# Gelu through Tanh, with its polynomial on GpSimd

## The diff under test

ScalarE now evicts the inner units with Identity (scale and bias as before). GpSimd makes w = v (c1 v^2 + c0) in three steps, ScalarE takes Tanh of a pair of tiles in place (a new letter, C), and GpSimd makes v (1 + tanh w), with the scale halved, before the two steps of the split, which stay. The two buffers for w lie in the halves of xt_high and xt_low that hold the chunks of the other core's tokens. The split goes from 3 to 7 steps per tile, in pairs of tiles, and the whole list is new.

```diff
+GELU_IN, GELU_CUBE = (2.0 / math.pi) ** 0.5, 0.044715
 ORDER = """
...
-    "h": [("split", f, m, step) for f in range(QCHUNKS) for m in range(HT) for step in range(3)],
+    "h": [("split", f, m + b, step) for f in range(QCHUNKS) for m in range(0, HT, 2) for steps in ((0, 1, 2), (3, 4, 5, 6))
+          for b in range(2) for step in steps],
+    "C": [("tanh", f, m) for f in range(QCHUNKS) for m in range(0, HT, 2)],
...
+        bent = [xt[:, QCHUNKS:].rearrange("p c k t -> p (c k t)").bitcast(F32).rearrange("p (b c) -> p b c", b=2)
+                for xt in (xt_high, xt_low)]
...
-                    last = act.activation(hid[:, (m + b) % (HT // 2), :], ps[:, RING_BANKS[place % 2] + b, :], ACT.Gelu,
+                    last = act.activation(hid[:, (m + b) % (HT // 2), :], ps[:, RING_BANKS[place % 2] + b, :],
+                                          ACT.Identity,
                                           bias=b1_col[:, m + b:m + b + 1], scale=gelu_scale[:, m + b:m + b + 1])
...
+            def tanh_of(f, m):
+
+                act.wait_ge(bent_ok, HT * f + m + 2)
+                val = bent[m // 2 % 2]
+                act.activation(val, val, ACT.Tanh).then_inc(tanh_ok, 1)
...
-                dve.tensor_scalar(hid_inverse[:, :], hid_inverse[:, :], TOP, None, ALU.mult).then_inc(scales_ok, 1)
+                dve.tensor_scalar(hid_inverse[:, :], hid_inverse[:, :], TOP / 2, None, ALU.mult).then_inc(scales_ok, 1)
...
-                val = hid[:, m % (HT // 2), :]
+                val, w = hid[:, m % (HT // 2), :], bent[m // 2 % 2][:, m % 2, :]
                 if step == 0:
-                    pool.wait_ge(ring_taken, HID_DONE[f, m | 1])
-                    at_least(pool, ring_taken, Y_DONE[f - 1] if f else 0)
-                    link(pool.tensor_tensor(val, val, hid_inverse[:, m:m + 1].to_broadcast([P, CHUNK]), ALU.mult))
+                    if m % 2 == 0:
+                        pool.wait_ge(ring_taken, HID_DONE[f, m | 1])
+                        at_least(pool, hid_ok, HT * f + m - 2)
+                        at_least(pool, ring_taken, Y_DONE[f - 1] if f else 0)
+                    link(pool.tensor_tensor(w, val, val, ALU.mult))
                 elif step == 1:
+                    link(pool.tensor_scalar(w, w, GELU_IN * GELU_CUBE, GELU_IN, ALU.mult, ALU.add))
+                elif step == 2:
+                    pool.tensor_tensor(w, w, val, ALU.mult).then_inc(bent_ok, 1)
+                elif step == 3:
+                    pool.wait_ge(tanh_ok, HT // 2 * f + m // 2 + 1)
+                    link(pool.tensor_scalar(w, w, 1.0, hid_inverse[:, m:m + 1], ALU.add, ALU.mult))
+                elif step == 4:
+                    link(pool.tensor_tensor(val, val, w, ALU.mult))
+                elif step == 5:
                     link(convert(hid_high[:, m, :], val))
                 else:
                     pool.tensor_tensor(hid_low[:, m, :], val, hid_high[:, m, :], ALU.subtract).then_inc(hid_ok, 1)
```

More of the change, by code:

```diff
@@ L6 @@
+import math
 import struct
@@ L91 @@
 ORDER = """
[L92 to L124, removed]
+0B8M1rWon2nGt7nMntt3r4tzWipnniUt5njGtMjnttrwpiwKWinjnjue6eeEetpfntwtZMnEfteiijjFereWqnnttnFtntEfeqii
@@ new lines @@
+jEjmFfmqmeeeFmQEfmmeEv%sFqvfmmmvF&vmmvsmqmvmmvqmm#kvmmvvmgmmvvmmvTvmmmvvmmXgm%mlmmlmmAmXm#mkllmRmmll
+TmXmmPmXmlmmlmmAm%XmXmkPmmXXmmPTXmmXmPamXm&lmmlmmXmPkmXmmXPTXmmmXPmXmXmPmdmAmXamAdm%mcXPXmmXPmXmXmSm
+XXmmPkmm#XmHmmHmmlmmhhlXhmmPTmXmkhmHmham&HmXmPTmXmmPhmCmXX#dmPhkmmXmXmPhThhhamdXmXmPmmXmXmXmmXmPmXmX
+mPkmhhXmmPm%amXXmPTXhmSXhhmmXmPhXhmhXhmmPmdXmXCmPmXmam%hHhhmmHkm&#XmmPdhmmXmXmPhmmXmhXhPTXmhSXmXmmPk
+ammXhmHdmmHTmXm&hm%PhXmhmXmPXmmhX#mPmmXXmkPammXXhmCmPTmXXhmmPmhXmmPmdXXmmPmSahXmdXmhmPXkm&hXmmhPXmhm
@@ new lines @@
+XmPmmXXmPaT%hmdXmXmmPm#mXmXmPkmmXmXPmXmhmXPTmamhhXShhXmmhX&mPdmmXmCPmhXXmmPkmXmm%XPhTmXhhammHmmHhhmm
+kX#mPmmXmhXmPmdXmPTmXmmXPmXhmmaymmySXmmykmmymXmPTmXmmXPmdX%mmymmy&mXmmPmXmXkm#PmmymmaymXmdmPmhbmXXmm
+PXmkhXhmhmPXmmHmmHmXmSPaTmmXXmPhhTmXmmXmCdkPmXmXh%mPmmXhh&mPmamXXmPmdmXhm#hXmXmXmmhPTXm&XmmPXmhhhXmm
+PmkhamXhXmPhmXShmXmhPTmXmdXmPmXmmCkhhhPmXmHammHd#mmhXmPmmhX%mXmmXPTXmkmmXhhhPhXhmmXhmP&ammXhXmPmXmhm
+%PXmXmPTmXhmmk#XPmmXSXmXmCmdXmm&HmmaHmXmmPXmhhmhhmXPdTmhXmXmPmmhXmPkmaXmhXhmPThhSXmmXmPmX%XmdmPmmXmP
@@ L125 @@
+ah#mhkXmXmPmmXhXhCmmdPmXmPhTmmXmPahmXmXmPXmmmXPSk&XmdXmPTXmhmhmXPmmaXhXmPmXmmXmXkmdmXPmmX#O&XXmmPPaT
+XmXmmPSmXhmXPmhmXdmPXmmXmPmhaX%my#mdkmymmXPTXmXmmPmmX&XmmPXmmmXkPmXmyyTmXamymmymmXPXmmXmPmXmymm%ykSX
+mXmPTmXmdmXPamXmXmmPmmXXmmPmmdXmXkPXmmPaTXXSOmXmPXmmXmbPmX&mXPXmdmPmaXXmmPmmdXXkSPTPPOaJdXXJSJXXJOXX
+JJXXPPPPaJdJ
 """
@@ L383, in build @@
         signs_ok, sums_ok, scales_ok, sign2_ok = sem("signs_ok"), sem("sums_ok"), sem("scales_ok"), sem("sign2_ok")
+        bent_ok, tanh_ok = sem("bent_ok"), sem("tanh_ok")
         hid_ok, y_taken, base_ok = sem("hid_ok"), sem("y_taken"), sem("base_ok")
@@ L974, in _ @@
                     gelus(args[0], args[1], args[2] - 1)
+                elif kind == "tanh":
+                    tanh_of(*args)
                 elif kind == "y" and args[-1] == 1:
```

## What the kernel has to compute

```python
xn  = layernorm(x)                       # x: 4 x 2048 x 256, 16 heads of 16
q, k, v = heads(xn @ Wq + bq), heads(xn @ Wk + bk), heads(xn @ Wv + bv)
att = softmax((q @ k.T + bias_table[clip(i - j + 2047, 0, 498)]) / (16 * temperature))
a   = merge(att @ v) @ Wp + bp
h   = gelu(xn @ (alpha1 * sign(w1)).T + b1, approximate=False)   # 1024 inner units
f   = h @ (alpha2 * sign(w2)).T + b2
out = x + a + f
```

## The kernel as it stood

| what | before |
|---|---|
| median of 3 runs | 417.99 us (417.69 to 471.09) |
| profiled execution | 418.57 us, span 416.8 us on the slowest core |
| TensorE busy | 402.9 us (97%) |
| VectorE busy | 371.4 us (89%) |
| ScalarE busy | 336.5 us (81%) |
| GpSimd busy | 198.9 us (48%) |
| chain that ended last | PE 84%, DVE 7%, ACT 2%, POOL 2% |

### Its profile

The page is one execution under the profiler, slowest core; times in us unless marked ns, Lnnn a source line. Parts: engine busy times, 40 slices in busy tenths (PEclk is TensorE's granted clock), DMA queues, the critical chain, the costliest instruction groups (busy, mean ns, idle before and its releaser), DMA issues.

```text
span 416.8 us, 8806 instructions; the slowest of 8 cores (413.9 to 416.8 us)
## 1 busy us (share of the span) xinstructions
PE 402.9 (97%) x3159; PEld 152.9 (37%) x3159; DVE 371.4 (89%) x783; ACT 336.5 (81%) x390; POOL 198.9 (48%) x278
## 2 busy tenths in 40 slices
PE   8799989999999999999999999999999999999996
PEld 8674532333332323332243332332323232532353
DVE  5868878999999999999999999999999999898634
ACT  1786646888989999999877888999998978788870
POOL 8854503133776656544220259665355362274220
PEclk9899988999999999999999999999999999999999
DMA  7723162623022402231313050225223231400002
GB/s 191 201 79 113 24 110 35 119 54 91 0 40 83 100 18 40 79 102 36 85 40 80 1 115 7 55 65 81 40 53 82 41 80 20 101 2 18 0 2 101
DMA packets 22517, 26.91 MB, mean 65 GB/s; under 512 B 5270, under 2 KB 15194, under 8 KB 22474
## 3 DMA queue, kind: packets, MB, share of 16 engines
q1 hardware_dynamic: 22474, 26.35, 27.3%
HBM read 18.72 MB, written 1.20 MB: 48 GB/s over the span
## 4 chain that ended last, share of the span: by engine, by line
PE 84%; DVE 7%; ACT 2%; POOL 2%; issue 2%; DMA 2%; SPq 1%; ACTq 0%; POOLq 0%; DVEq 0%
PE ps L690 28%; PE ps L643 20%; PE ps L664 13%; PE ps L592 4%; DVE peaks L1107 4%; PE ps L674 2%; PE ps L759 2%; PE ps L620 2%; PE ps L779 2%; PE ps L760 2%; PE ps L743 2%; PE ps L702 1%; PE ps L584 1%; PE ps L744 1%; DMA k_stack<-k_part 1%
## 5 line engine op out<-in xcount | busy, mean ns | idle before, releaser
L1107 DVE TENSOR_REDUCE peaks<-ps 128x1 f32<-128x512 f32 x448 | 282.6, 683 | 14.2 <-PE ps L643 11.3
L896 ACT ACTIVATE exps<-ps 128x1024 f32<-128x1024 f32 x256 | 249.8, 1023 | 23.3 <-PE ps L664 16.6
L643 PE MATMUL ps<-k_stack,q_stack 48*128 48x512 f16 x512 | 137.8, 385 | 1.7 <-DMA k_stack<-k_part 0.6
L690 PE MATMUL ps<-exps,v_ones 128*32 128x512 f32 x1024 | 135.8, 604 | 0.0
L664 PE MATMUL ps<-q_stack,k_stack 50*128 50x512 f16 x512 | 112.6, 382 | 2.0 <-ACT exps L896 1.4
L643 PEld LDWEIGHTS ps<-k_stack,q_stack 48*128 48x128 f16 x512 | 37.1, 93 | 115.8 <-DVE peaks L1107 84.4
L1362 POOL TENSOR_SCALAR peak_rest<-peak 128x4 f32<-128x4 f32 x32 | 7.1, 221 | 120.5 <-DVE peak L1112 90.4
L1104 DVE CUSTOM_DVE_ANT_0 ps<-ps,bias_max 128x512 f32<-128x512 f32 x64 | 42.8, 715 | 1.0 <-PE ps L643 0.9
L664 PEld LDWEIGHTS ps<-q_stack,k_stack 50*128 50x128 f16 x512 | 26.1, 94 | 38.1 <-ACT exps L896 26.1
L690 PEld LDWEIGHTS ps<-exps,v_ones 128*32 128x32 f32 x1024 | 20.4, 108 | 40.8 <-issue 36.6
L1248 POOL TENSOR_TENSOR early<-early,zero_col 128x512 f16<-128x512 f32 x16 | 16.6, 1040 | 21.3 <-DVE x_in L1132 14.9
(11 more groups left out here) (170 smaller groups left out, 449.6 us busy)
## 6 DMA issues: line engine op xcount, KB each, us to landing
bias_max<-bias_dram SPq DMA_DIRECT2D x16, 640.0 KB, 4.8
bias_exp<-bias_dram SPq DMA_DIRECT2D x32, 80.0 KB, 2.9
x_in<-in_x SPq DMA_DIRECT2D x4, 512.0 KB, 7.9
q_stack<-q_part SPq DMA_DIRECT2D x30, 64.0 KB, 2.4
k_stack<-k_part SPq DMA_DIRECT2D x30, 64.0 KB, 2.3
k_stack<-k_part SPq DMA_DIRECT2D x34, 32.0 KB, 2.0
q_stack<-q_part SPq DMA_DIRECT2D x34, 32.0 KB, 2.0
hid_parts<-in_w1t SPq DMA_DIRECT2D x1, 1024.0 KB, 12.2
```

Source lines behind the costliest of these rows:

```text
L643: pe.matmul(ps[:, max_slot(place), :], q_stack[rows, n % SLOTS, queries], k_stack[rows, n % SLOTS, pair * CHUNK:(pair + 1) * CHUNK], start ...
L690: last = pe.matmul(ps[g * VCOLS:(g + 1) * VCOLS, ATT_BANK, :], v_ones[:, key_tile, n, :], exps[:, tile % RING, :], start=quad == 0, stop=q ...
L896: act.activation(exps[:, at:at + len(tiles), :], ps[:, bank:bank + len(tiles), :], ACT.Exp, scale=scale_of_exps).then_inc(ring_taken, 1)
L1107: dve.tensor_reduce(into, src, AX.X, ALU.max).then_inc(unit_done, 1)
```

## On the chip

Change in run time: +0.45%.

| | kernel before | changed kernel |
|---|---|---|
| median | 417.79 us (20 runs) | 419.79 us (20 runs) |
| ratio | | 1.0045, 95% interval 1.0031 to 1.0060 |
| spans of the eight cores, profiled run | 413.9 to 416.8 us | 410.6 to 418.2 us |
| TensorE's mean granted clock by core | 0.988 to 0.991 | 0.980 to 0.996 |
| ScalarE busy | 336.5 us | 326.3 us |

The change is 0.45% slower. 414.5 us and a gain were forecast. Both kernels have a few runs far above the rest, which the ratio leaves out.

The account below looks back on a forecast made before the run. From about 100 to 350 us the exchange between VectorE's reductions and TensorE's scores was taken as the bound. About half of ScalarE's 7.2 us net was to reach the end: 418.0 - 3.5 = 414.5 us, range 409.5 to 419.5 us.

Parts of the forecast that it names:

- ScalarE's freed time: ScalarE, third in line: 15.4 us of table loads go, about 8.2 us of Tanh come, 7.2 us net, about half at the end.
- shorter last stretch: After the rounds: exponentials run earlier and shorten the end, where VectorE and ScalarE have about 9 us of slack each.
- 3.5 us forecast for the rounds: Whole gain at the end, about half of ScalarE's 7.2 us net, expected by a shorter last stretch: 418.0 to 414.5 us.
- its new work: GpSimd's added products and two-step tensor_scalars per inner unit: 100 us more, 199 to about 299 us, mostly off the path.
- GpSimd late with the peaks: Rival: near-full GpSimd makes TensorE wait, 0.5 us lost in each of 16 rounds, 422.5 us; no separate chance given.

## Looking back

### Why the prediction was wrong

**The outcome.** The kernel became 0.45% slower (1.0045, 1.0031 to 1.0060), 419.79 us where 414.5 was forecast. The main cause is the new order of the setup, not the Tanh form. It issues the load of 640 KB of bias rows right ahead of a load of keys at about 35 us. TensorE then waits for those keys, 2.0 us or more on six of eight cores, and on these its clock falls to half for 3.4 to 10.2 us. With that one load issued at about 22 us instead, and nothing else changed, the kernel took 415.06 us against 417.1 of before (0.9956); with the whole setup in the old order 414.81 us (0.9935). The kernel before with the new setup took 423.77 us (1.0153).

**The step that failed: the setup got no term.** The sum began at 100 us. It took the new list as an arrangement of GpSimd's steps, and the part ahead of 100 us as unchanged. The diff had the new list in full. It differs from the old one from its first letter on, and both the place of the bias load and the swap of the two 1 MB weight loads could be read from it. TensorE was busy for only 51.79 of the first 60 us before, and the granted clock was 0.96 there and 0.93 from 60 to 100 us: this was the stretch with waits, and the only one ahead of the last 5 us in which the clock was not full. That is where a new order can do harm, and the forecast gave it no term.

**The size of that step.** Core by core, two terms add up to nearly all of it: the wait for the keys and half of the time at half clock. Against the fastest core, the slowest waited 2.3 us longer and lost 5.1 us to the clock, 7.4 us together, and ended 7.6 us later. The six others give 4.6, 4.1, 3.7, 3.4, 3.1 and 0.8 us by the same estimate, and ended 5.0, 5.4, 4.0, 3.2, 2.5 and 0.8 us later. So on the slowest core the clock is the larger term, and on the others, with falls of 3.4 us (1.7 us lost), it is about as large as the wait or smaller. A run shows that the clock costs by itself: with 11 matmuls put into the wait, which keep TensorE busy, the kernel took 416.6 us (0.9975), 2.9 us less, though the keys came no earlier. Moving the load gave 3.7 us. The 0.8 us between the two are not clear of noise, and the 11 matmuls take 2.72 us themselves, so they don't measure the delay. All this is of the slowest core: cores whose keys were in time ended at 410.6 and 411.4 us in the same run in which the slowest took 418.2, and the average core of the changed kernel, 413.9 us, is no slower than that of before (414.5). A load whose landing varies from core to core costs the kernel the worst of eight.

**ScalarE's freed time: larger than forecast, and worth less.** The forecast had 12 table loads of 1.283 us go and 8 Tanh passes of 1.02 us come, 7.2 us net, and half of it at the end. The loads fell from 14 to 2, the Tanh passes took 8.5 us, and ScalarE's busy time fell by 10.2 us; 3.3 us of that I can't assign to a group. The page "ScalarE: Activation LUTs" of the Trainium skill, section "Table sets: the hidden batching unit", lists exp and tanh in one set; the trace agrees, with one load at the exponentials where there were seven.

What it was worth can be read from VectorE's peaks: the last reduction of each round, so that they mark the rounds. The table gives the first peak, the last, the end, and an estimate of what the clock took away behind the first peak: half of the time at half clock (the falls of the last 5 us, which all cores have, are left out).

| kernel, core | first peak | last peak | end | first peak to end | of it lost to the clock |
|---|---|---|---|---|---|
| before, 5 | 47.0 | 391.6 | 416.8 | 369.8 | 6.8 / 2 = 3.4 |
| before, 0 | 45.5 | 388.6 | 413.9 | 368.4 | 3.4 / 2 = 1.7 |
| changed, 3 | 45.7 | 386.6 | 410.6 | 364.9 | 0 |
| changed, 1 | 52.5 | 394.2 | 418.2 | 365.7 | 1.1 / 2 = 0.6 |
| changed with the old setup, 5 | 48.0 | 389.2 | 413.2 | 365.2 | 0 |

At full clock, over all eight cores, the first peak to the end takes 366.3 to 367.8 us before (median 366.7) and 364.8 to 365.4 us now (median 365.0), 1.7 us less. Of this, 1.3 us lie behind the last peak: 25.2 to 25.8 us before, 24.0 to 24.5 now. That is the shorter last stretch that was forecast, but not by the reason given. The kernel before has no table load there (its last one stands at 293 us), and with Gelu and its loads put back under the new order this stretch took 24.0 to 24.7 us as well: it comes with the order. From the first peak to the last, where the 12 loads stood that went, 0.5 us remain by the medians (341.4 and 340.9 us). The rest of the 2.7 to 4.9 us between the old and the new rows of the table is a fall of the clock that only the old order has, 1.7 us on five cores and 3.4 on three. It begins at 57 to 59 us on all eight cores, between 0.8 us ahead of and 0.5 us behind the end of a wait of 1.4 us of TensorE for the first exponential, whose engine loaded its table just then:

```profile
56.53 1.28 ACT L896 ACT_TABLE_LOAD   x1 [0.98 <-PE ps L664]
...
57.83 1.02 ACT L896 ACTIVATE exps<-ps 128x1024 f32<-128x1024 f32 x1
...
58.91 0.61 PE L664 MATMUL ps<-q_stack,k_stack 50*128 50x512 f16 x2 [1.44 <-ACT exps L896]
```

```profile
58.00:65.00 7.00, 6.09 (x17) 1.34 (x18) 3.69 (x7) 3.42 (x5) 0.97 (x4) 0.55 0.62 94
```

In the changed kernel with the old setup the same seven microseconds run at 1.00, with 32 matmuls instead of 17, though the table load is still there: the new order leaves TensorE no wait above 0.6 us at that place. With Gelu put back under the new order no core has this fall, and the kernel before with the new setup has it on seven cores of eight, so it goes with the order of the rounds and not with Gelu. So the 3.5 us forecast for the rounds came about near its size (with the old setup the changed kernel took 0.9935 of before, 2.7 us less) and by luck: half or more of it is that fall, 1.3 us are the new order behind the last peak, and for ScalarE's 10.2 us 0.5 us are left, which still hold all else that changed between the peaks. What the loads' removal would be worth by itself, under the old order, no run shows. The row that tells it was in the trace of before: from 100 to 350 us it shows no wait of TensorE for ScalarE. ScalarE being busy 93% of a stretch (55.64 of 60 us) did not put its table loads on the path.

**GpSimd.** The forecast priced its new work at 100 us, and it took 60.6. The tensor_scalars were priced at 2.1 us each from rows of 16 partitions with 512 columns, and took 0.62 and 0.69 us on 128 partitions. Rows of another shape were read as if the time per column carried over. The danger that was named as the strongest, GpSimd late with the peaks, did not come: from 100 to 350 us TensorE waited 0.9 us in all, none of it for GpSimd, with GpSimd busy 192 of 250 us.

**The range.** The range given, 409.5 to 419.5 us, held the kernel with the load moved (415.06) and with the old setup (414.81), and missed the measured one by 0.3 us. The rival that was named, GpSimd late with the peaks, would have given the right direction for the wrong reason.

### What to carry to other kernels

Where a change brings a new order for the whole program, price the setup apart from the steady part: compare the queue's order of the large loads first, and give each load that now stands ahead of an awaited one its landing time. Read the spans and clocks of all cores, as a wait of two or three microseconds that differs from core to core costs the slowest of them, and here the half clock that came with it took 5.1 us of the slowest core and 1.7 us of five others. An engine's busy share doesn't say that its time is on the path; ask whether the bounding engine ever waits for it, and ask again for each list: taking 12 table loads out, with a new order made for it, shortened the rounds by 0.5 us between the first peak and the last, and putting 16 of them into that order in place of the Tanh passes lengthened them by 11.7 us.

### What the runs showed of the hardware

- TensorE's clock has two levels in all of these records. Around a wait of 2.0 to 3.5 us for keys it fell to 0.50 on six cores of the changed kernel, between 0.1 us ahead of the wait's end and 1.4 us behind it, and came back after 3.4 us on five of them and 10.2 us on one. The length of a wait alone doesn't tell whether it falls: a wait of 1.4 us went with a fall on all eight cores of the kernel before and with none on core 6 of the changed one, and with the new setup under the kernel before a core waited 2.7 us with no fall.
- Falls in the first 20 us cost next to nothing (a core with 7 us of it and one without ended at 417.2 and 417.0 us in the run with 24 matmuls), and one at 43 to 54 us its full half (an estimate of 5.1 us for the clock and 2.3 us for the longer wait, 7.4 us, where that core ended 7.6 us behind the fastest).
- A table load took 1.283 us in each kernel, with 0.1 us of idle time ahead of all eight of those at the Gelu. The page "ScalarE: Activation LUTs" of the Trainium skill, section "What ACT_TABLE_LOAD costs", gives the same 1283 ns and 1.38 us of drain more for a switch. Here ScalarE went from an eviction to the load and on to the next one without such a gap, and by the measurement a switch costs 1.28 us.
- An 11-matmul fill of 128x128 in float32 is 22 instructions and took 2.72 us, about 0.12 us each.
